# Relation transforms of a graph layer in three rounded products instead of FP32 products

### What does this kernel compute?

```python
h = layernorm(x)
transformed = einsum('ni,rio->rno', h, weight)             # weight: 16 x 256 x 256
msg = transformed[rel_type, src] * norm
x = x + segment_sum(msg, dst, num_segments=3125)
# then one mixture-of-experts layer: route once on the mean, take the 2 best of 8 experts
xf = layernorm(x)
y = gelu(xf @ W1[e] + b1[e]) @ W2[e] + b2[e]               # for the two chosen experts
x = x + layer_norm(w0*y0 + w1*y1 + xf) * gamma + beta
```

### What does the change do?

The 32 FP32 products of a tile become 96 products of rounded parts (low x high, high x low, high x high). The 16 relations of a tile go in five chunks of three or four relations; of each chunk's sums, ScalarE makes the high part and VectorE the rest, in two buffers. One chunk goes with each group whose tile is ready; 119 of the 125 chunks go inside the groups, the others behind them. The weights are split once, in five chunks, with groups 1 to 5. The order of the work on ScalarE, VectorE and TensorE within a group is changed to put these between the gathered rows' parts. The parts need room: x is no longer kept in SBUF but loaded again tile by tile (`xt`), the two results of a tile (`x1_d`, `xl_d`) are stored to DRAM, and the expert stage loads them group by group (`load_group`). The load of the expert weights moves into the loop that stores the tiles. The ring is laid out by relation first.

```diff
-UNITS = N_RELS * KH
-PER_GROUP = 6
+
+CHUNKS = ((0, 3), (3, 6), (6, 9), (9, 12), (12, 16))
+NC = len(CHUNKS)
+MOST = max(b - a for a, b in CHUNKS)
+N_CHUNKS = NT * NC
 
 
 def plan():
 
     at, out = 0, []
     for g in range(NGR):
-        start = at
-        while at < NT * UNITS and at - start < PER_GROUP and GROUPS_FOR[at // UNITS] < g + (at < UNITS):
-            at += 1
-        out.append((start, at))
-    out.append((at, NT * UNITS))
-    return out
-
-
-PLAN = plan()
+        ready = at < N_CHUNKS and GROUPS_FOR[at // NC] < g
+        out.append(at if ready else None)
+        at += ready
+    return out, at
+
+
+CHUNK_WITH, N_INSIDE = plan()
+
+LAST_CHUNKS = N_CHUNKS - NC
+AHEAD = 2
+assert LAST_CHUNKS - 2 <= N_INSIDE <= LAST_CHUNKS
 
 FIRST_CHECK = 20
 CHECK_TILE = next(t for t in range(NT) if GROUPS_FOR[t] > FIRST_CHECK + 12)
 
-DONE_AT = [next(g for g in range(NGR + 1) if PLAN[g][1] >= (t + 1) * UNITS) for t in range(NT)]
-assert all(TILES_BEFORE[g] == 0 or DONE_AT[TILES_BEFORE[g] - 1] <= g for g in range(NGR))
+DONE_AT = [CHUNK_WITH.index(t * NC + NC - 1) if t * NC + NC <= N_INSIDE else NGR for t in range(NT)]
...
         r_w = region(32768)
         w = at("w", [P, N_RELS, KH, D], F32, r_w)
+        w_lo = at("w_lo", [P, N_RELS, KH, D], F32R, r_w)
         g_hi = at("g_hi", [P, 2, NQ, TG], F32R, r_w)
         g_lo = at("g_lo", [P, 2, NQ, TG], F32R, r_w + 16384)
+
+
+        r_whi = region(32768)
+        x = at("x", [P, NT, D], F32, r_whi)
+        w_hi = at("w_hi", [P, N_RELS, KH, D], F32R, r_whi)
+        gamma = at("gamma", [P, D], F32, r_whi)
+        beta = at("beta", [P, D], F32, r_whi + 1024)
+        x1_g = at("x1_g", [P, 2, 2, D], F32, r_whi + 2048)
+        xl_g = at("xl_g", [P, 2, 2, D], F32, r_whi + 6144)
+
+
+        sum_hi = sb("sum_hi", [P, 2, KH * MOST, P], F32R)
+        sum_lo = sb("sum_lo", [P, 2, KH * MOST, P], F32R)
...
-            for r in range(N_RELS):
-                sp.dma_start(w[:, r, :, :], w_in[r].rearrange("(h p) o -> p h o", p=P)).then_inc(w_here, 16)
+            for c, (r0, r1) in enumerate(CHUNKS):
+                sp.dma_start(w[:, r0:r1, :, :], w_in[r0:r1].rearrange("r (h p) o -> p r h o", p=P)
+                             ).then_inc(w_here[c], 16)
...
+            def load_w1():
+
+                sp.wait_ge(summed, NGR)
+                for e in range(N_EXPERTS):
+                    sp.dma_start(w1_all[:, e, :, :], w1_in[e].rearrange("(h p) f -> p h f", p=P)).then_inc(w1_in_sem, 16)
+
+            late = next(t for t in range(NT) if DONE_AT[t] + 4 >= NGR)
+            for t in range(NT):
+                b = xt_of(t)
+                sp.wait_ge(x1_ready, t + 1)
+                sp.dma_start(x1_d[t * P:(t + 1) * P, :], xt[:, b, :]).then_inc(x1_stored[b], 16)
+                if t == late:
+                    load_w1()
+                sp.wait_ge(xl_ready, t + 1)
+                sp.dma_start(xl_d[t * P:(t + 1) * P, :], xl[:, t % 2, :]).then_inc(xl_stored[t % 2], 16)
+                if t + 2 < NT - 1:
+                    sp.wait_ge(x1_stored[b], 16 * (t // 2) + 16)
...
+                    sp.dma_start(xt[:, b, :], x_in[(t + 2) * P - OFF:(t + 3) * P - OFF, :]).then_inc(xt_here[b], 16)
...
+            def load_group(gi, b, n):
+                rows = bass.ds(gi * TG, n * P)
+                for tile, rows_d in ((xl_g, xl_d), (x1_g, x1_d)):
+                    sp.dma_start(tile[:, b, 0:n, :], rows_d[rows, :].rearrange("(s p) d -> p s d", p=P)
+                                 ).then_inc(group_in[b], 16)
+
+
+            sp.wait_ge(transformed, NT)
+            load_group(0, 0, 2)
+            sp.dma_start(gamma[:], gamma_in.unsqueeze(0).to_broadcast([P, D])).then_inc(bc_in, 16)
+            sp.dma_start(beta[:], beta_in.unsqueeze(0).to_broadcast([P, D])).then_inc(bc_in, 16)
+            load_group(1, 1, 2)
...
+            load_group(2, 0, 2)
             store_out(1, 1)
+            load_group(3, 1, 2)
             with sp.Fori(1, NG // 2 - 1) as i:
                 for b in range(2):
                     store_out(2 * i + b, b)
+                    load_group(2 * i + b + 2, b, 2)
...
-            def split_hi(gr):
-                if gr >= 2:
-                    act.wait_ge(summed, gr - 1)
-                for j in tiles_of(gr):
-                    act.wait_ge(gathered[j % (4 * GT)], 16 * (j // (4 * GT)) + 16)
-                    nc.scalar.activation(hi[:, j % (2 * GT), :], gath[:, j % (4 * GT), :], ACT.Copy,
-                                         scale=norm_flat[:, j:j + 1]).then_inc(hi_ready, 1)
+            def split_hi(j):
+                act.wait_ge(gathered[j % (4 * GT)], 16 * (j // (4 * GT)) + 16)
+                nc.scalar.activation(hi[:, j % (2 * GT), :], gath[:, j % (4 * GT), :], ACT.Copy,
+                                     scale=norm_flat[:, j:j + 1]).then_inc(hi_ready, 1)
...
-                    act.wait_ge(transformed, TILES_BEFORE[gr])
+                    act.wait_ge(sumlo_ready, NC * TILES_BEFORE[gr])
...
+            def weights_hi(c):
+                r0, r1 = CHUNKS[c]
+                act.wait_ge(w_here[c], 16)
+                nc.scalar.activation(w_hi[:, r0:r1, :, :], w[:, r0:r1, :, :], ACT.Copy).then_inc(whi_ready, 1)
+
+            def sums_hi(i):
+                t, c = divmod(i, NC)
+                r0, r1 = CHUNKS[c]
+                if i >= 2:
+                    act.wait_ge(chunk_done, i - 1)
+                if c == 0:
+                    act.wait_ge(evacuated, GROUPS_FOR[t])
+                if i == 0:
+                    act.wait_ge(ring_zeroed, 1)
+                col, n = t * P % RN, rows_of(t)
+                nc.scalar.activation(sum_hi[:, i % 2, 0:KH * (r1 - r0), 0:n],
+                                     agg_units[:, KH * r0:KH * r1, col:col + n], ACT.Copy).then_inc(sumhi_ready, 1)
...
-                split_hi(gr)
+                tiles = tiles_of(gr)
+                if gr >= 2:
+                    act.wait_ge(summed, gr - 1)
+                split_hi(tiles[0])
                 if gr == 0:
                     act.wait_ge(places_ready, 1)
+                if gr > 1:
+                    evacuate(gr - 2)
+                split_hi(tiles[1])
+                if 1 <= gr <= NC:
+                    weights_hi(gr - 1)
+                if CHUNK_WITH[gr] is not None:
+                    sums_hi(CHUNK_WITH[gr])
+                if gr < NGR - 1:
+                    split_hi(tiles[2])
...
+            for i in range(N_INSIDE, LAST_CHUNKS):
+                sums_hi(i)
             evacuate(NGR - 1)
-            for t in range(NT):
-                if DONE_AT[t] + 3 >= NGR:
-                    root(t)
-                if t == NT - 1:
-                    nc.scalar.activation(warm[:, 0:1], ident[0:1, 0:1], ACT.Exp)
-                if DONE_AT[t] + 6 >= NGR:
-                    keep(t)
+            for c in range(NC):
+                sums_hi(LAST_CHUNKS + c)
+                for t in range(NT - 1):
+                    if c == AHEAD - 1 and DONE_AT[t] + 3 >= NGR:
+                        root(t)
+                    if c == NC - 2 and t < NT - 2 and DONE_AT[t] + 6 >= NGR:
...
+            def weights_lo(c):
+                r0, r1 = CHUNKS[c]
+                dve.wait_ge(whi_ready, c + 1)
+                V.scalar_tensor_tensor(out=w_lo[:, r0:r1, :, :], in0=w[:, r0:r1, :, :], scalar=1.0,
+                                       in1=w_hi[:, r0:r1, :, :].bitcast(F32), op0=ALU.mult, op1=ALU.subtract
+                                       ).then_inc(wlo_ready, 1)
+
+            def sums_lo(i):
+                t, c = divmod(i, NC)
+                r0, r1 = CHUNKS[c]
+                dve.wait_ge(sumhi_ready, i + 1)
+                col, n = t * P % RN, rows_of(t)
+                V.scalar_tensor_tensor(out=sum_lo[:, i % 2, 0:KH * (r1 - r0), 0:n],
+                                       in0=agg_units[:, KH * r0:KH * r1, col:col + n], scalar=1.0,
+                                       in1=sum_hi[:, i % 2, 0:KH * (r1 - r0), 0:n].bitcast(F32), op0=ALU.mult,
+                                       op1=ALU.subtract).then_inc(sumlo_ready, 1)
...
                 split_lo(tiles[0])
+                if gr > 1:
+                    carry(gr - 1)
                 for t in range(NT):
                     if gr == DONE_AT[t] + 3:
                         moments(t)
                     if gr == DONE_AT[t] + 4:
-                        refined(t)
+                        refine(t)
                 split_lo(tiles[1])
                 for t in range(NT):
                     if gr == DONE_AT[t] + 3:
                         half_variance(t)
                     if gr == DONE_AT[t] + 4:
-                        normalise(t)
+                        refined(t)
+                if 1 <= gr <= NC:
+                    weights_lo(gr - 1)
+                if CHUNK_WITH[gr] is not None:
+                    sums_lo(CHUNK_WITH[gr])
                 if gr < NGR - 1:
                     split_lo(tiles[2])
                 for t in range(NT):
```

(185 more changed lines are left out.)

63 lines of the change are left out of this document (38 added, 25 removed).

### What did one profiled run look like?

The page is one execution under the profiler, slowest core; times in us unless marked ns, Lnnn a source line. Parts: engine busy times, 40 slices in busy tenths (PEclk is TensorE's granted clock), DMA queues, the critical chain, the costliest instruction groups (busy, mean ns, idle before and its releaser), DMA issues.

```text
span 769.0 us, 14529 instructions
## 1 busy us (share of the span) xinstructions
PE 710.0 (92%) x4571; PEld 661.0 (86%) x4571; DVE 504.5 (66%) x1211; ACT 460.0 (60%) x916; POOL 489.0 (64%) x515
## 2 busy tenths in 40 slices
PE   1189999999999999999999999999999599999993
PEld 1179889989999999999999999999998499999993
DVE  6575777866666666666666766677651677766763
ACT  4365776676677657667756766766750664553550
POOL 5477777777777777777777777777730162443441
PEclk9999999999999999999999999999999799999998
DMA  8953333333333333333333333333325100000001
GB/s 262 323 177 103 104 103 104 103 93 101 104 104 103 104 103 101 107 104 102 98 103 103 104 104 104 102 102 101 104 58 217 56 2 26 27 15 27 27 14 34
DMA packets 38623, 75.57 MB, mean 98 GB/s; under 512 B 7982, under 2 KB 22782, under 8 KB 38554
## 3 DMA queue, kind: packets, MB, share of 16 engines
q0 software_dynamic: 19968, 54.55, 24.6%
q1 hardware_dynamic: 18074, 19.34, 7.6%
q10 hardware_dynamic: 512, 0.85, 0.4%
HBM read 68.30 MB, written 6.41 MB: 97 GB/s over the span
## 4 chain that ended last, share of the span: by engine, by line
PE 71%; POOL 12%; issue 6%; DMA 4%; ACT 2%; DVE 2%; ACTq 0%; POOLq 0%; DVEq 0%
PE ps L1273 33%; PE ps L1251 17%; POOL gath L443 12%; PE ps L1211 7%; PE ps L1212 6%; PE ps L1213 6%; DMA gath<-xn_d,idx_col 3%; ACT xn L569 1%; DMA src_rows<-in_src_dram 1%; PE ps L1282 1%; DVE lo L872 0%; ACT hi L591 0%; DMA xn_d<-xn 0%; DVE stat L743 0%; ACT ring L604 0%
## 5 line engine op out<-in xcount | busy, mean ns | idle before, releaser
L443 POOL DMA_INDIRECT gath<-xn_d,idx_col x416 | 411.1, 988 | 134.1 <-issue 114.5
L1273 PE MATMUL ps<-w,ring 128*128 128x256 f32 (+1 forms) x1600 | 367.5, 379 | 0.0
L1273 PEld LDWEIGHTS ps<-w,ring 128*128 128x128 f32 (+1 forms) x1600 | 294.5, 189 | 35.1
L591 ACT ACTIVATE hi<-gath,norm_col 128x256 fp32r<-128x256 f32 x416 | 200.0, 506 | 142.9 <-DMA gath<-xn_d,idx_col 114.6
L872 DVE SCALAR_TENSOR_TENSOR lo<-gath,norm_col,hi 128x256 fp32r<-128x256 f32 x416 | 187.2, 478 | 39.0 <-ACT hi L591 37.9
L1251 PE MATMUL ps<-sel,hi 128*128 128x176 f32 (+2 forms) x832 | 191.2, 312 | 21.6 <-DVE lo L872 15.5
L1251 PE MATMUL ps<-sel,lo 128*128 128x176 f32 (+2 forms) x832 | 168.4, 284 | 0.0
L1251 PEld LDWEIGHTS ps<-sel,hi 128*128 128x128 f32 x832 | 137.3, 195 | 30.7 <-issue 15.3
L604 ACT ACTIVATE ring<-ps 128x896 f32 (+1 forms) x139 | 129.9, 935 | 22.3 <-issue 17.7
L866 DVE TENSOR_TENSOR sel<-iota,ps 128x816 fp32r<-128x816 f32 (+1 forms) x139 | 138.1, 994 | 0.7 <-issue 0.4
L1251 PEld LDWEIGHTS ps<-sel,lo 128*128 128x128 f32 x832 | 131.0, 195 | 0.0
(11 more groups left out here) (157 smaller groups left out, 573.1 us busy)
## 6 DMA issues: line engine op xcount, KB each, us to landing
gath<-xn_d,idx_col POOLq DMA_INDIRECT x416, 2.8
w<-in_L_gnn_weight_dram SPq DMA_DIRECT2D x16, 256.0 KB
w_all<-in_L_ffn_W_dram SPq DMA_DIRECT2D x8, 512.0 KB, 7.1
out_dram<-o SPq DMA_DIRECT2D x10, 256.0 KB, 2.1
x<-in_x_dram SPq DMA_DIRECT2D x2, 640.0 KB, 7.0
xn_d<-xn SPq DMA_DIRECT2D x2, 640.0 KB, 3.3
w_raw<-in_L_ffn_W_dram SPq DMA_DIRECT2D x2, 512.0 KB, 4.2
x<-in_x_dram SPq DMA_DIRECT2D x1, 768.0 KB, 7.4
```

The source lines that it names most:

```text
L443: nc.gpsimd.indirect_dma_start(out=gath[:, slot, :], out_offset=None, in_=xn_d, in_offset=bass.IndirectOffsetOnAxis(ap=idx_flat[:, j:j + 1 ...
L591: nc.scalar.activation(hi[:, j % (2 * GT), :], gath[:, j % (4 * GT), :], ACT.Copy, scale=norm_flat[:, j:j + 1]).then_inc(hi_ready, 1)
L1273: done = mm(bank[4 + t % 2][0:n, 0:D], agg[:, h, r, col:col + n], w[:, r, h, :], start=k == 0, stop=k == UNITS - 1)
```

### How long did it take before?

| what | before |
|---|---|
| median of 3 runs | 771.54 us (770.99 to 774.02) |
| the profiled execution's own time | 770.85 us |
| its span | 769.0 us |
| TensorE matmuls busy (PE) | 710.0 us, 92% |
| VectorE busy (DVE) | 504.5 us, 66% |
| ScalarE busy (ACT) | 460.0 us, 60% |
| GpSimd busy (POOL) | 489.0 us, 64% |
| transforms, busy on PE | 367.5 us in 1,600 records, two for each of the 800 FP32 products |
| gathers, busy on POOL | 411.1 us in 416, idle before them 134.1 us, 114.5 us of it issue |
| bytes read, written | 68.30 MB, 6.41 MB |

### What happened to the run time?

Run time went up by 3.2%.

The changed kernel takes 797.13 us (median of 4 runs, 793.63 to 799.37) against 772.4 us (median of 4) for the kernel before: ratio 1.0317, 95% interval 1.0293 to 1.0341. It is slower by about 25 us. The profiled execution took 799.37 us, with a span of 797.6 us.

The account below looks back on a forecast made before the run. The prediction took GpSimd's gathers, 3.80 us per group, as the bound, perhaps a few us slower. A tail about 12 us shorter, less 2 to 3 us returned, led from 772.4 us to 762 us, range 752 to 780.

Parts of the forecast that it names:

- the gathers set the pace of the stage: Gather stage: GpSimd issues 416 gathers, one per 1.27 us, three a group, so 3.80 us per group.
- a faster TensorE could not shorten it by much: Gather stage: gathers and TensorE both run near 3.8 us per group, so speeding TensorE alone gains little.
- I expect the gathers still to set it, perhaps a few us slower: Gather stage after the change: gathers remain the limit, with ScalarE and VectorE at 90 to 96% of their pace.
- the 1.27 us of a gather: Gather stage: GpSimd's time per gather, from 79 issued in 100 us, its idle time being issue time.
- The way to slower that was named: Gather stage: ScalarE and VectorE, waiting on each other, need 4.0 us per group, adding 28 us; slower overall had 0.25.
- The costs of a chunk: Work added per chunk in the gather stage: 0.9 us on ScalarE and 1.05 us on VectorE.
- TensorE's saving: Transforms: three rounded products take 0.36 us instead of 0.44 us for one FP32; TensorE falls to about 3.5 us per group.
- The gain behind the gathers: Tail after the last gather: without TensorE's backlog, its last transform ends at 584 to 587, not 597.1, about 12 us earlier.
- The later expert-weight load, reloaded rows and five weight splits may return 2 to 3 us: Costs of the change set against the tail's gain: together they lose 2 to 3 us of it.

### Why was the prediction wrong?

**Main cause: VectorE's instructions with two SBUF operands hold up GpSimd's gathers.** The change adds 125 of them (1.01 us each, the low parts of the sums), placed between the low parts of two row tiles (128 gathered rows each), so that they run back to back for about 2 us. The gathers' records grew from 411.1 to 440.0 us, and the stage from first to last gather from 536.5 to 565.6 us, where the whole span grew by 28.6 us. With one operand of that instruction moved to PSUM (its result is then zero, so that kernel leaves out the sums' low parts) and VectorE busy with it as long as before, 124.7 us, the changed kernel's gathers took 409.2 us and the kernel 772.3 us, ratio 0.9994 to the kernel before. Adding 125 instructions of that size, whose result nothing reads, with two SBUF operands to the kernel before made it 801.82 us; with one operand in PSUM, 774.47 us (772.6 without them).

- That the gathers set the pace of the stage, and that a faster TensorE could not shorten it by much, was right: the chain after is GpSimd's, with 44% and 25% of issue.
- The step that failed is "I expect the gathers still to set it, perhaps a few us slower": the 1.27 us of a gather was taken as a constant of GpSimd, while it depends on what VectorE does beside it. The term "perhaps a few us" measured 29 us.
- The trace before held a warning that was not read. The gathers' mean was 988 ns and the shortest 942, and 71 gathers took over 1.05 us; 68 of these end 0.40 to 0.45 or 0.80 to 0.84 us after the low part of a row tile, which has two SBUF operands as well. An estimate from these figures: 416 gathers at 945 ns would take 393 us, so the 411.1 us already held about 18 us of delay.
- The way to slower that was named, ScalarE and VectorE waiting on each other at 4.0 us a group (787 us), was the wrong mechanism; that the stage came out at 4.08 us a group (565.6 us over 416 gathers, three to a group), near that figure, is luck. The costs of a chunk were sized well (0.9 and 1.05 us estimated, 0.88 and 1.01 measured); with the same work on VectorE but a PSUM operand the gathers kept their old pace, with VectorE 87% and ScalarE 83% busy from 300 to 400 us (90 to 96% had been foreseen for both).
- TensorE's saving was sized well too (three rounded products 0.12 us apart for one of 0.44 us), but it bought little, since TensorE was not what the stage waited for: with the PSUM operand the time from first to last gather fell by 1.8 us only, from 536.5 to 534.7.
- The gain behind the gathers was mis-sized. About 12 us was expected from TensorE no longer lagging; from the last gather's issue to TensorE's last transform it took 32.2 us before (564.90 to 597.1) and 25.6 after (594.43 to 620.1), a gain of 6.6 us. TensorE was through with the last sums 7.2 us after the last gather was issued, not 3 to 5, since TensorE was still a group or two behind the gathers; two chunks followed, 5.3 us, where one or two (2.3 to 4.6 us) had been allowed; the last tile's 13.2 us were as foreseen (2 and 11.5).
- "The later expert-weight load, reloaded rows and five weight splits may return 2 to 3 us": from the mean that opens routing to the end 5.3 us were lost. About 3.1 us of it is one wait, ahead of the routing product; the other 2.2 us lie behind that product and were not followed. After, then before:

```profile
624.34 0.21 DVE L1205 TENSOR_REDUCE mean<-mean_sum 128x2 f32<-128x50 f32 x1 [1.44 <-ACT acc L725]
...
627.76 0.25 PE L1506 MATMUL ps<-wr,mean 128*1 128x8 f32 x4 [4.11 <-issue]
```

```profile
601.05 0.20 DVE L1046 TENSOR_REDUCE mean<-mean_sum 128x2 f32<-128x50 f32 x1 [1.19 <-ACT acc L614]
...
601.39 0.24 PE L1339 MATMUL ps<-wr,mean 128*1 128x8 f32 x4 [1.04 <-DVE mean L1046]
```

The mean is followed by the product after 0.34 us before and 3.42 us after. Loading the expert weights earlier, from 22.3 us ahead of the mean instead of 14.8, left that wait at 3.5 us and the time at 797.02 us, so the load is not its cause. TensorE waits there for nothing that the profile shows as a semaphore. One thing in the traces goes with it. DMA queue 8 carries instructions alone, in packets of 16 KB; the page of the changed kernel has

```profile
q8 instruction: 39, 0.64, 0.3%
```

where the kernel before has 32. In the changed kernel, and in its versions with the PSUM operand and with the earlier load, such a packet starts 0.5 to 0.8 us after the mean begins, and the product follows 1.6 us after the packet's end each time. In the kernel before and its two versions with added instructions the product comes ahead of that packet, 0.34 us behind the mean. That points to TensorE waiting for its own instructions; no run changed this alone, so it is not shown.

Without the hold-up by the sums' low parts, the change is worth about nothing. With the PSUM operand the span of 770.1 us splits into 29.7 us to the first gather (28.4 before), 534.7 of gathers (536.5), 32.5 to the mean (36.2) and 173.2 to the end (168.0). What the faster transforms save there is spent behind.

### What carries over to other kernels?

Where GpSimd makes the descriptors of the transfers that set the pace, count VectorE's instructions with two SBUF operands as a cost on GpSimd, not on VectorE alone: here VectorE stood at 66 to 68% busy, and 125 more such instructions cost 25 to 29 us. One operand in PSUM, where that is to be had, took the cost away at the same duration (998 against 1,006 ns in the changed kernel), and long runs back to back cost most. Before moving work onto an engine that has idle time, look at the records of its neighbours at the moments when it is busy: a spread between the shortest and the mean record of an instruction of fixed size (942 and 988 ns here) can be a sign that something is already shared.

### What did the runs show of the hardware?

The hold-up is sharp. A gather takes 0.94 to 0.95 us when nothing interferes. In the changed kernel one issued 0.1 to 0.7 us after a two-operand instruction of about 0.96 us or more began was always late (51 of 51; 54 of 54 with such instructions added to the kernel before), and of those over 1.3 us most (45 of 47) ended 0.40 to 0.45 us after the run of such instructions, which makes gathers of up to 2.0 us. Of all 115 gathers over 1.05 us there, 69 ended 0.40 to 0.45 us and 45 ended 0.80 to 0.84 us after an instruction with two SBUF operands, so a gather looks to be held at one of two places of its record.

Shorter instructions of the same kind hold it as well, for less. In the kernel before, with the low parts of row tiles alone, 0.48 us each, singly or up to three in a row, 68 of the 71 gathers over 1.05 us ended at those same distances after one, and all but one of the 71 took no more than 1.27 us. With one operand in PSUM an instruction of the same length as the chunk's delayed none (0 of 46 in the changed kernel, 0 of 33 in the kernel before). There the PSUM operand was one repeated column; an addition with 256 different elements in PSUM, 0.41 us long, delayed none of 8 gathers placed where a row tile's low part delayed 73 of 74.

The Trainium skill, page "SBUF — State Buffer", section "SBUF: two separate sides", names two SBUF inputs as a case of the lock, "only against a GpSimd op that reads SBUF", and tells of transfers whose descriptors GpSimd cannot write while VectorE runs in a two-port mode. Here the gathers were stretched by plain instructions with two SBUF inputs, at about 0.8 elements per ns (768 in 0.96 us); whether it is GpSimd's read or its writing of descriptors that is held, no run here shows.
